# Experts taken four at a time with their 64-row rests side by side, the softplus sum kept in PSUM, two interleaved chains in the head, and a new table of slots

## The chip, the cores and the metric

One core of a Trainium2 chip runs the whole program. The metric is the device time of one execution in microseconds (us), from launch to the end. TensorE does the matrix products (its records are called PE), VectorE is DVE, ScalarE is ACT, GpSimd is POOL, and SyncE (SP) issues most DMAs. All data are 32-bit floats; each matrix product of two such operands is two records in the profile, a transpose is one.

## The reference

Four images (b = 0 to 3) give 192 tokens each of width 192; then comes one Mamba block with a layer norm, and one mixture of 64 experts with a layer norm. Cut to what is computed:

```python
h = patches @ W + b                                    # 4 x 192 tokens x 192
xn = layernorm(h) * ln_w + ln_b
xc, z = split(xn @ in_proj.T)                          # 384 channels each
xs = silu(causal_conv4(xc) + conv_b)
dtp, Bm, Cm = split(xs @ x_proj.T, [12, 64, 64])
dt = softplus(dtp @ dt_proj.T + dt_b)                  # 384 channels
for t in range(192):                                   # 64 states for each channel
    s = exp(dt[t] * A) * s + dt[t] * Bm[t] * xs[t]
    y[t] = sum_over_states(s * Cm[t])
h1 = layernorm(h + h + ((y + xs * D) * silu(z)) @ out_proj.T)
rw = top-8 of softmax(h1 @ router.T), scaled to sum 1  # 64 experts
out = layernorm(h1 + sum_e rw[:, e] * ((silu(h1 @ gate_e) * (h1 @ up_e)) @ down_e))
```

gate_e and up_e are 192 x 64, down_e is 64 x 192. Every expert is computed for every token and weighted with rw, which is zero for most.

## The kernel before, in words

The 384 channels lie in three chunks c of 128 partitions. The 64 states are taken four at a time, so a batch has 16 groups of 3 chunks, 48 **steps**; v counts them over the four batches (0 to 191). The work of a step:

- ACT makes four decays exp(dt * A) (`decay`, L862) up to three steps ahead, and scales the turned u with B (`scale_u`, L875, L879; POOL does one of six, L1209).
- TensorE turns these back into PSUM (`spread`, L584 to L592): two halves e = 0, 1 into the two banks pX, each of which waits until the scan before the last has read it.
- DVE runs the recurrence over time (`scan`, L1086), two instructions for each step.
- POOL multiplies by C (`contract`, L1219), and TensorE adds the result up over the states (`add_y`, L606, L608) two steps later.

Each engine runs an order written out by hand. Beside its own steps a batch carries pieces of its neighbours, as generators with due times in **slots**, two to a step: `front(b + 1)` (embedding, norm, in_proj, convolution, x_proj, dt_proj, softplus) and `tail(b - 1)` (out_proj, norm, router, top 8). Tables such as `PE_AT` or `DVE_EARLY` (for b = 1) hold the slots. The experts of batch b - 1 run in pairs k = 0 to 31; the tables `MOE_STEPS` (batches 0 and 1) and `MOE_LAST` (batch 2) name the step of each pair, so pairs of one batch run on into the first 16 steps of the batch after the next. The experts of the last batch stand alone behind the last step.

A pair is two experts. `gate_up` (L646) makes gate and up: the 192 input rows are two chunks of 96 rows, so four products of 96 rows, 128 output rows and 192 columns (8 records) go into one bank, pG[0] and pG[1] in turn. ACT takes tanh of half the gate (`gate_tanh`, L894), DVE multiplies twice (`gate_product`, L1093, L1096), POOL weighs with rw (`weigh`, L1230), and `down` (L658) adds two products (4 records) into pM. In the last stretch six banks take turns (`ALONE`), and `keep_clock` issues products of zeros where TensorE would stand idle.

The softplus of `front` is max(x, 0) plus a polynomial of degree 8 in exp(-|x|) (L1026, L1030). It runs in PSUM; its sum with vmax goes to SBUF as dt (L1038), and u = dt * xs / 2 is made of two SBUF operands (L1044). `turn_u` (L512) then turns u, and `copy_uT` takes it out. For b = 0 the three chunks go one after the other, two before the first scan and one after it.

## Time and profile before

| What | us |
|---|---|
| Median of 3 runs | 709.76 (709.45 to 712.61) |
| The profiled execution | 710.16 |
| Its span, first to last instruction | 708.3 |
| Head, to the first scan | 31.8 |
| Steps of batch 0 | 31.8 to 166.3 |
| Steps of batch 1, with 22 pairs | 166.3 to 310.6 |
| Steps of batch 2, with 32 pairs | 310.6 to 464.0 |
| Steps of batch 3, with 42 pairs | 464.0 to 620.3 |
| Last stretch: tail, 32 pairs, norm, store | 620.3 to 708.3 |

The stretches are bounded by the start of each batch's first scan. Matmul records overlap each other, so TensorE's work is counted here by the distance from one record's start to the next, not by the duration of one.

### The profile page before, as it was taken

The page shows a single profiled execution, that of the slowest core. Times are in us where ns is not written, and L with a number is a line of the kernel's source. Part 1 is how long each engine was busy: PE and PEld are TensorE (multiplying, and loading weights), DVE is VectorE, ACT ScalarE, POOL GpSimd, SP SyncE. Part 2 cuts the span into 40 slices and gives each one's busy share as a digit, 9 for nine tenths or more (in the row PEclk, how much of TensorE's full clock was granted, in tenths as well). Part 3 has the DMA queues.
Part 4 walks back from the last instruction along what each step waited for, and adds up shares of the span by engine and source line. Part 5 has one row for each costly group of instructions (what it writes and reads, how often), then busy time and mean ns, then how long its engine had stood idle before and what let it go on. Part 6 is the DMA issues. An engine that isn't in the chain of part 4 may idle for free.

```text
span 708.3 us, 14433 instructions
## 1 busy us (share of the span) xinstructions
PE 655.3 (93%) x4724; PEld 619.4 (87%) x4724; DVE 530.6 (75%) x953; ACT 492.3 (70%) x1334; POOL 503.7 (71%) x437
## 2 busy tenths in 40 slices
PE   8789899889889999999999999999989999998996
PEld 8679888788769988889998988899989999998996
DVE  3788868788898879977898789878967766734332
ACT  2589659579999687789698787788868766412111
POOL 0158776579999777788899687888987878723332
PEclk9999999899999999999999999999999999999998
DMA  8401103111124434444174325443086554305771
GB/s 233 148 25 66 46 1 93 45 45 54 48 70 131 134 101 125 141 134 134 58 195 140 113 92 141 144 135 115 21 247 170 147 154 114 115 23 145 209 203 50
DMA packets 50963, 79.86 MB, mean 113 GB/s; under 512 B 7197, under 2 KB 26090, under 8 KB 50890
## 3 DMA queue, kind: packets, MB, share of 16 engines
q1 hardware_dynamic: 49696, 78.59, 37.9%
q8 instruction: 39, 0.64, 0.4%
q10 hardware_dynamic: 1194, 0.35, 0.3%
q14 instruction: 34, 0.28, 0.1%
HBM read 77.93 MB, written 0.98 MB: 111 GB/s over the span
## 4 chain that ended last, share of the span: by engine, by line
PE 53%; ACT 18%; DVE 18%; issue 9%; POOL 1%; DVEq 0%; ACTq 0%; POOLq 0%
PE pG L646 13%; ACT da L862 10%; DVE hs L1086 9%; PE pM L658 8%; PE pX L590 6%; ACT dT L875 4%; PE pX L584 4%; PE pYa L606 3%; PE pYb L606 2%; PE pX L592 2%; PE pX L646 2%; DVE pF L1030 2%; PE pX L586 2%; PE pYa L608 2%; PE pF L521 2%
## 5 line engine op out<-in xcount | busy, mean ns | idle before, releaser
L1219 POOL TENSOR_TENSOR hc<-hs,cb 128x768 f32<-128x768 f32 x192 | 349.8, 1828 | 99.2 <-DVE hs L1086 50.5
L1086 DVE TENSOR_TENSOR_SCAN hs<-da,pX 128x384 f32<-128x384 f32 x384 | 352.7, 944 | 57.9 <-PE pX L592 20.8
L862 ACT ACTIVATE da<-dt,aneg 128x191 f32<-128x191 f32 x768 | 282.1, 446 | 0.0
L646 PE MATMUL pG<-h1T,gu_w 96*128 96x192 f32 x864 | 173.1, 328 | 0.0
L646 PEld LDWEIGHTS pG<-h1T,gu_w 96*128 96x128 f32 x864 | 138.3, 191 | 0.5 <-issue 0.5
L590 PE MATMUL pX<-idn,dT 128*128 128x128 f32 x576 | 113.0, 278 | 16.4 <-DVE hs L1086 14.0
L1230 POOL TENSOR_TENSOR hm<-hm,rwb 128x192 f32<-128x192 f32 x128 | 75.9, 597 | 53.9 <-DVE hm L1096 27.6
L658 PE MATMUL pM<-dn_w,hm 128*96 128x192 f32 x512 | 103.3, 328 | 4.8 <-issue 2.3
L875 ACT ACTIVATE dT<-uT,bt 128x384 f32<-128x384 f32 x192 | 106.9, 607 | 0.8 <-PE pX L586 0.6
L590 PEld LDWEIGHTS pX<-idn,dT 128*128 128x128 f32 x576 | 72.9, 141 | 36.7 <-issue 22.3
L606 PE MATMUL pYa<-idn,hc 128*128 128x128 f32 x512 | 102.5, 282 | 0.8 <-POOL hc L1219 0.4
L894 ACT ACTIVATE hm<-pG 128x192 f32<-128x192 f32 x108 | 34.8, 323 | 87.3 <-PE pG L646 86.8
L658 PEld LDWEIGHTS pM<-dn_w,hm 128*96 128x96 f32 x512 | 78.7, 164 | 7.1 <-issue 6.8
L606 PEld LDWEIGHTS pYa<-idn,hc 128*128 128x128 f32 x512 | 83.1, 199 | 1.5 <-POOL hc L1219 1.0
L592 PE MATMUL pX<-idn,dT 128*128 128x128 f32 x288 | 78.7, 273 | 0.0
L1093 DVE SCALAR_TENSOR_TENSOR hm<-hm,pG 128x192 f32<-128x192 f32 x108 | 36.9, 342 | 51.6 <-ACT hm L894 51.3
L584 PE MATMUL pX<-dT,uT 128*128 128x128 f32 x384 | 65.7, 296 | 10.1 <-DVE hs L1086 8.3
L608 PE MATMUL pYa<-idn,hc 128*128 128x128 f32 x256 | 70.2, 274 | 0.0
L584 PEld LDWEIGHTS pX<-dT,uT 128*128 128x128 f32 x384 | 53.6, 201 | 16.5 <-issue 12.3
L1209 POOL TENSOR_SCALAR dT<-uT,bt 128x384 f32<-128x384 f32 x48 | 59.8, 1246 | 0.0
L606 PE MATMUL pYb<-idn,hc 128*128 128x128 f32 x256 | 51.3, 283 | 0.0
L606 PEld LDWEIGHTS pYb<-idn,hc 128*128 128x128 f32 x256 | 41.9, 199 | 0.0
(174 smaller groups left out, 737.5 us busy)
## 6 DMA issues: line engine op xcount, KB each, us to landing
gu_w<-wgu SPq DMA_DIRECT2D x128, 192.0 KB, 3.8
cb<-c_dram SPq DMA_DIRECT2D x64, 384.0 KB, 4.2
dn_w<-wd SPq DMA_DIRECT2D x128, 96.0 KB, 2.3
rwb<-rw_dram SPq DMA_DIRECT2D x64, 192.0 KB, 3.8
xb<-x SPq DMA_DIRECT2D x4, 192.0 KB, 3.2
inw<-in_w SPq DMA_DIRECT2D x1, 576.0 KB, 4.9
out<-outb SPq DMA_DIRECT2D x4, 144.0 KB, 3.3
outw<-out_w SPq DMA_DIRECT2D x1, 288.0 KB, 6.2
```

The source lines that it names most:

```text
L584: pe.matmul(o[:, a * T:a * T + TA], uT[:, 0, 0, ch], dT[:, slot, 2 * e + a, 0:128], start=True, stop=True, skip_group_check=True)
L590: pe.matmul(o[:, a * T:a * T + TA], dT[:, slot, 2 * e + a, ch], idn[:, 0:128], start=True, stop=True, is_transpose=True, skip_group_check= ...
L592: pe.matmul(pair(o)[:, :, TA:T], dT[:, slot, 4 + e, ch], idn[:, 0:128], start=True, stop=True, is_transpose=True, skip_group_check=True).t ...
L606: pe.matmul(y_sum[c][:, 0:128], hc[:, v % HC, e, 0:TA, a], idn[:, 0:128], start=(first and a == 0), stop=(last and a == 1), is_transpose=T ...
L608: mm = pe.matmul(y_sum[c][:, 128:256], hc[:, v % HC, e, TA:T, :].rearrange("p t a -> p (t a)"), idn[:, 0:128], start=False, stop=last, is_ ...
L646: mm = pe.matmul(o[:, g * 256:g * 256 + T], gu_w[:, kk % ER, c, g, :], h1T[:, mb % 2, c, :], start=(c == 0), stop=(c == 1))
L658: mm = pe.matmul(pM[0:TT, t * E:(t + 1) * E], hm[:, kk % MR, t * TT:(t + 1) * TT], dn_w[:, kk % ER, :], start=(k == 0 and t == 0), stop=(k ...
L862: act.activation(da[:, v % DA, a * T + 1:(a + 1) * T], dt[:, b % 2, c, 1:T], ACT.Exp, scale=aneg[:, c, n:n + 1]).then_inc(s["da_ready"], 1)
L875: act.activation(to, at, ACT.Copy, scale=bt[:, b % 2, n:n + 1]).then_inc(s["dT_act"], 1)
L1086: dve.tensor_tensor_scan(hs[:, v % HS, at], da[:, v % DA, at], pX[(2 * v + e) % XS][:, 0:2 * T], 0.0, ALU.mult, ALU.add).then_inc(s["scan_ ...
L1219: pool.tensor_tensor(hc[:, v % HC].rearrange("p e t a -> p e a t"), hs[:, v % HS].rearrange("p (e a t) -> p e a t", e=2, a=2), cb[:, G % C ...
L1230: pool.tensor_tensor(hm[:, kk % MR, :], hm[:, kk % MR, :], rwb[:, g % 2, k % 4, :], ALU.mult).then_inc(s["hm_ready"], 1)
```

## The change

**Experts.** Two pairs become a quad q = 0 to 15. The 192 input rows are cut into 128 and 64. `gate_main` makes, for each pair a of the quad, gate and up with 128 rows (four products in all). `gate_rest` adds the 64 remaining rows: the rests of pair 0 lie on partitions 0 to 63 and those of pair 1 on 64 to 127, in weights and in h1T alike, and the two pairs write to two different banks. For this h1T holds rows 128 to 191 twice; `tail` makes them with four products instead of two transposes, and the router takes 128 and 64 rows. tanh, the two products of `gate_products` and `weigh` now take both banks, 384 columns, in one instruction. A quad fills pG[0] and pG[1] together, so the next quad's first product waits for the quad before (`hm2_done`); in the last stretch three pairs of banks take turns. Loads are one for a quad, twice as large.

**Slots.** `MOE_STEPS` and `MOE_LAST` count half steps now, `QUAD_AT` holds the offset of each piece of a quad, and most other tables have new numbers. 20 quads instead of 42 pairs lie in the steps of batch 3, 16 in those of batch 2, 12 (their downs 10) in those of batch 1.

**Softplus.** For b > 0 the sum with vmax stays in PSUM, u reads it there, and ACT copies it to dt (`dt_copied`); `turn_u` and the decays of the first group wait for this copy. For b = 0 the chains of chunks 0 and 1 alternate, and chunk 2 runs in SBUF (vabs), its first steps before the first scan and its last four behind it.

**Head of ACT.** aneg, dsk_half and dskip are made after dt_proj's results are taken out, not before.

```diff
-            def gate_up(mb, k, g):
-                kk = mb * PAIRS + k
-                o = gate_bank(mb, k)
-                if g == 0:
...
-                    elif kk >= GS:
-                        pe.wait_ge(s["hm2_done"], kk - GS + 1)
-                for c in range(2):
-                    mm = pe.matmul(o[:, g * 256:g * 256 + T], gu_w[:, kk % ER, c, g, :], h1T[:, mb % 2, c, :],
-                                   start=(c == 0), stop=(c == 1))
+            def gate_main(mb, q, a):
+                qq = mb * QUADS + q
+                if a == 0:
...
+                    elif qq > 0:
+                        pe.wait_ge(s["hm2_done"], qq)
+                for g in range(2):
+                    pe.matmul(gate_banks(mb, q)[:, a, g * 256:g * 256 + T], gu_w[:, qq % ER, 2 * a + g, :],
+                              h1T[:, mb % 2, 0, :], start=(g == 0), stop=False, skip_group_check=True)
+
+            def gate_rest(mb, q):
+                qq = mb * QUADS + q
+                for g in range(2):
+                    for a in range(2):
+                        rows = slice(a * 64, a * 64 + 64)
+                        mm = pe.matmul(gate_banks(mb, q)[:, a, g * 256:g * 256 + T], gu_w[rows, qq % ER, 4 + g, :],
+                                       h1T[rows, mb % 2, 1, :], start=False, stop=True, skip_group_check=True)
+                mm.then_inc(s["gu_done"], 1)
...
+QUAD_AT = dict(gu0=0, gu1=1, gu2=2, tanh=4, gate=5, up=5, weigh=4, dn0=8, dn1=5, load=0)
...
-                    f.done(dve.tensor_tensor(dt[:, p, cs, :], poly, vmax[:, cs, :], ALU.add))
+                    f.done(dve.tensor_tensor(poly, poly, vmax[:, cs, :], ALU.add))
...
-                        ins = dve.scalar_tensor_tensor(u[:, cs, to], dt[:, p, cs, at_t], 0.5, xs[:, p, cs, at_t], ALU.mult,
+                        ins = dve.scalar_tensor_tensor(u[:, cs, to], poly[:, :, at_t], 0.5, xs[:, p, cs, at_t], ALU.mult,
...
+                poly = [pG[1][:, c * T:(c + 1) * T].rearrange("p (c t) -> p c t", t=T) for c in range(2)] + [vabs[:, 2:3, :]]
...
+                        act.activation(dt[:, p, c0:c1, :], softplus(b, c0, c1), ACT.Copy).then_inc(s["dt_copied"], c1 - c0)
...
-                for k in range(2):
+                for t in range(2):
+                    pe.transpose(pF[:, t * TT:(t + 1) * TT], h1[:, b % 2, t, 0:128], idn[0:TT, 0:TT])
+                for r in range(2):
                     for t in range(2):
...
+                        mm = pe.matmul(pF[r * 64:r * 64 + 64, T + t * TT:T + (t + 1) * TT], h1[:, b % 2, t, 128:E],
+                                       idn[0:TT, 0:TT], start=True, stop=True)
```

TensorE in the middle of batch 3 before: idn, dT are a `spread`, idn, hc an `add_y`, h1T, gu_w a gate or up, dn_w, hm a down.

```order
L646 MATMUL pG<-h1T,gu_w 128x192 x2
L590 MATMUL pX<-idn,dT 128x128 x2
L592 MATMUL pX<-idn,dT 128x2x64
L646 MATMUL pG<-h1T,gu_w 128x192 x2
L606 MATMUL pYa<-idn,hc 128x128 x2
L608 MATMUL pYa<-idn,hc 128x128
L658 MATMUL pM<-dn_w,hm 96x192 x4
L646 MATMUL pG<-h1T,gu_w 128x192 x4
```

The same place now, with the four rests (L654) in a row, and the four downs (L671) just ahead of the next quad's first products (L646):

```order
L646 MATMUL pGG<-h1T,gu_w 128x192 x2
L592 MATMUL pXX<-idn,dT 128x128 x2
L594 MATMUL pXX<-idn,dT 128x2x64
L608 MATMUL pYY<-idn,hc 128x128 x2
L610 MATMUL pYY<-idn,hc 128x128
L654 MATMUL pGG<-h1T,gu_w 128x192 x4
L592 MATMUL pXX<-idn,dT 128x128 x2
L594 MATMUL pXX<-idn,dT 128x2x64
L608 MATMUL pYY<-idn,hc 128x128 x2
L610 MATMUL pYY<-idn,hc 128x128
L671 MATMUL pM<-dn_w,hm 96x192 x4
L646 MATMUL pGG<-h1T,gu_w 128x192 x2
```

A gate and an up came and went in every step or so; now a quad's products fall into three half steps and its downs into one.

VectorE at the first scan (hs) before, with chunk 2's whole polynomial behind the scan and in PSUM:

```order
L1086 SCALAR_TENSOR_TENSOR hs<-da,pX 128x384 x2
L1026 TENSOR_SCALAR pG<-vexp 128x192
L1030 SCALAR_TENSOR_TENSOR pG<-pG,vexp 128x192 x8
L1038 TENSOR_TENSOR dt<-pG,vmax 128x192
L1044 SCALAR_TENSOR_TENSOR u<-dt,xs 128x192
L1044 SCALAR_TENSOR_TENSOR u<-dt,xs 128x64
```

And now:

```order
L1092 TENSOR_SCALAR vabs<-vexp 128x192
L1103 TENSOR_TENSOR dt<-pGG,vmax 128x192
L1095 SCALAR_TENSOR_TENSOR vabs<-vabs,vexp 128x192
L1108 SCALAR_TENSOR_TENSOR u<-dt,xs 128x192
L1108 SCALAR_TENSOR_TENSOR u<-dt,xs 128x64
L1095 SCALAR_TENSOR_TENSOR vabs<-vabs,vexp 128x192 x3
L1169 SCALAR_TENSOR_TENSOR hs<-da,pXX 128x384 x2
L1095 SCALAR_TENSOR_TENSOR vabs<-vabs,vexp 128x192 x4
L1103 TENSOR_TENSOR dt<-vabs,vmax 128x192
```

Five of chunk 2's nine steps have moved ahead of the scan, and all of them read two SBUF operands.

## Rows read from the trace of the kernel before

**Rows 1.** Page, part 1: busy us (share of span) and instructions of each engine.

```profile
PE 655.3 (93%) x4724; PEld 619.4 (87%) x4724; DVE 530.6 (75%) x953; ACT 492.3 (70%) x1334; POOL 503.7 (71%) x437
```

**Rows 2.** Windows by stretch: length, busy us (records) per engine, TensorE clock, DMA share, GB/s.

```profile
31.80:166.30 134.50, 118.28 (x921) 110.40 (x919) 111.33 (x157) 103.67 (x307) 96.22 (x67) 0.96 0.14 47
166.30:310.60 144.30, 132.33 (x953) 120.12 (x951) 123.78 (x210) 121.11 (x318) 123.34 (x95) 0.99 0.36 106
310.60:464.00 153.40, 147.07 (x1073) 138.85 (x1074) 130.45 (x235) 125.73 (x333) 128.29 (x108) 1.00 0.44 127
464.00:620.30 156.30, 152.58 (x1108) 148.10 (x1109) 118.77 (x209) 114.82 (x306) 129.08 (x112) 1.00 0.47 135
620.30:708.30 88.00, 78.59 (x494) 76.89 (x492) 30.61 (x101) 15.34 (x44) 24.61 (x47) 0.96 0.45 127
```

**Rows 3.** Chain of waits in 464 to 620.3 us, shares by engine and line.

```profile
by line: PE pG L646 31.0%; PE pM L658 14.1%; PE pX L590 11.1%; ACT da L862 8.3%; DVE hs L1086 6.4%; PE pYa L606 5.5%; PE pX L592 4.9%; PE pYb L606 3.5%; ACT dT L875 3.3%; issue 3.0%; PE pYa L608 2.6%; PE pYb L608 1.7%; ACT dT L879 1.4%; PE 
```

**Rows 4.** Chain of waits, pieces: start us, length us, engine, tile, line, records.

```profile
651.60 1.30 PE pX L646 x8
...
697.83 3.92 PE pM L658 x24
```

**Rows 5.** Windows of TensorE line 646 (gate and up), then of line 658 (down).

```profile
464.00:620.30 156.30, 66.98 (x336) 53.36 (x336) 1.00 0.47 135
...
464.00:620.30 156.30, 32.70 (x167) 25.22 (x168) 1.00 0.47 135
```

**Rows 6.** Timeline, TensorE around 266 us: start, length, line, shapes, records merged.

```profile
265.57 0.27 PE L608 MATMUL pYa<-idn,hc 128*128 128x128 f32 x1
265.77 0.91 PE L500 MATMUL pF<-cd,dtw 13*128 13x192 f32 x4
266.62 0.92 PE L646 MATMUL pG<-h1T,gu_w 96*128 96x192 f32 x4
267.37 0.28 PE L590 MATMUL pX<-idn,dT 128*128 128x128 f32 x1
```

**Rows 7.** Timeline, TensorE around 257 us, B projection in the middle.

```profile
256.14 0.78 PE L476 MATMUL pF<-xpw,xs 128*128 128x64 f32 x6
256.85 0.68 PE L480 MATMUL pF<-xpw,xs 128*64 128x32 f32 x12
257.46 0.33 PE L590 MATMUL pX<-idn,dT 128*128 128x128 f32 x1
```

**Rows 8.** Groups by shape: count, busy us, mean ns, idle before and what ended it.

```profile
L1219 POOL TENSOR_TENSOR hc<-hs,cb 128x768 f32<-128x768 f32 x192 | 349.8, 1828 | 99.2 <-DVE hs L1086 50.5 <-issue 37.8 <-PE pX L586 7.1
...
L1230 POOL TENSOR_TENSOR hm<-hm,rwb 128x192 f32<-128x192 f32 x128 | 75.9, 597 | 53.9 <-DVE hm L1096 27.6 <-DMA rwb<-rw_dram 26.0
...
L1093 DVE SCALAR_TENSOR_TENSOR hm<-hm,pG 128x192 f32<-128x192 f32 x108 | 36.9, 342 | 51.6 <-ACT hm L894 51.3
...
L894 ACT ACTIVATE hm<-pG 128x192 f32<-128x192 f32 x108 | 34.8, 323 | 87.3 <-PE pG L646 86.8
...
L1030 DVE SCALAR_TENSOR_TENSOR pF<-pF,vexp 128x384 f32<-128x384 f32 x24 | 13.3, 553 | 0.3
```

**Rows 9.** Timeline of 124 to 129 us, and the window just behind it.

```profile
124.86 1.82 POOL L1219 TENSOR_TENSOR hc<-hs,cb 128x768 f32<-128x768 f32 x1 [1.99 <-DVE hs L1086]
...
125.07 1.97 DVE L1044 SCALAR_TENSOR_TENSOR u<-dt,xs 128x192 f32<-128x192 f32 x2
...
128.05 1.20 PE L584 MATMUL pX<-dT,uT 128*128 128x128 f32 x4 [1.87 <-DVE hs L1086]
...
127.00:134.00 7.00, 5.95 (x28) 5.98 (x29) 4.01 (x6) 1.73 (x6) 3.66 (x3) 0.52 0.21 56
```

**Rows 10.** Timeline of VectorE and GpSimd around 34 us.

```profile
33.90 3.17 DVE L1030 SCALAR_TENSOR_TENSOR pG<-pG,vexp 128x192 f32<-128x192 f32 x8
...
33.76 1.82 POOL L1219 TENSOR_TENSOR hc<-hs,cb 128x768 f32<-128x768 f32 x1 [8.53 <-DVE hs L1086]
```

**Rows 11.** Timeline of TensorE at 645 us, after the last batch's routing weights.

```profile
645.16 0.86 PE L658 MATMUL pM<-dn_w,hm 128*96 128x192 f32 x4 [2.05 <-issue]
```

More of the change, by code:

```diff
@@ L383, in _ @@
                 load_c(G)
+            moe = [Background(experts(mb)) for mb in range(NB - 1)]
             for b in range(NB):
@@ L403, in _ @@
                     w.rest()
+            moe[NB - 2].rest()
             Background(tail(NB - 1)).rest()
             Background(store(NB - 2)).rest()
-            for k in range(PAIRS):
-                experts(NB - 1, k)
+            Background(experts(NB - 1)).rest()
             Background(store(NB - 1)).rest()
@@ new lines, in gate_ups, with downs @@
+            def gate_ups(mb):
+                for q in range(QUADS):
+                    for a in range(2):
+                        yield quad_at(mb, q, ("gu0", "gu1")[a])
+                        gate_main(mb, q, a)
+                    yield quad_at(mb, q, "gu2")
+                    gate_rest(mb, q)
+            def downs(mb):
+                for q in range(QUADS):
+                    for a in range(2):
+                        yield quad_at(mb, q, ("dn0", "dn1")[a])
+                        down(mb, q, a)
@@ L670, in _ @@
             turn_u(0, (1,))
+            moe = [(Background(downs(mb)), Background(gate_ups(mb))) for mb in range(NB - 1)]
             for b in range(NB):
@@ L678, in _ @@
                     v = b * STEPS + st
-                    pairs = MOE_AT[v]
-                    ahead = [(mb, k + 1) for mb, k in pairs if k + 1 < PAIRS]
                     if v + 1 < NB * STEPS:
@@ L717, in _ @@
                 back_y(NB - 1, (c,))
[L718 removed]
             pe.wait_ge(s["rwT_ready"], NB - 1)
             out_proj(NB - 1, (0, 1))
[L721 to L729 removed]
+            last = Background(tail(NB - 1))
+            last.upto(PE_AT["out_proj"])
+            for w in moe[NB - 2]:
+                w.rest()
+            last.rest()
+            for q in range(EARLY, ALONE):
+                gate_up(NB - 1, q)
+            for q in range(QUADS):
+                down(NB - 1, q, 0)
+                down(NB - 1, q, 1)
+                if q + ALONE < QUADS:
+                    gate_up(NB - 1, q + ALONE)
         @block.scalar
@@ L900, in _ @@
             act.activation(alog[:, :, :], alog[:, :, :], ACT.Exp).then_inc(s["a_exp"], 1)
+            first.upto(SLOTS)
+            act.wait_ge(s["w_embed"], 16 * len(WEIGHTS["w_embed"]))
+            for e in range(2):
+                scale_u(0, e)
             act.wait_ge(s["a_exp"], 1)
@@ L1160, in _ @@
             first.upto(SLOTS - 1)
+            moe = [Background(gate_products(mb)) for mb in range(NB - 1)]
             for b in range(NB):
@@ L1189, in _ @@
                 take_y(NB - 1, c)
-            Background(tail(NB - 1)).rest()
+            last = Background(tail(NB - 1))
+            last.upto(DVE_AT["h1"])
+            moe[NB - 2].rest()
+            last.rest()
             Background(finish(NB - 2)).rest()
-            for k in range(PAIRS):
-                gate_product(NB - 1, k)
+            Background(gate_products(NB - 1)).rest()
             Background(finish(NB - 1)).rest()
@@ L1264, in _ @@
             scale_u(0)
+            moe = [Background(weighs(mb)) for mb in range(NB - 1)]
             for b in range(NB):
@@ L1285, in _ @@
                     x.rest()
-            Background(tail(NB - 1)).rest()
+            last = Background(tail(NB - 1))
+            last.rest()
+            moe[NB - 2].rest()
             Background(finish(NB - 2)).rest()
-            for k in range(PAIRS):
-                weigh(NB - 1, k)
+            Background(weighs(NB - 1)).rest()
             Background(finish(NB - 1)).rest()
```

399 lines of the change are left out of this document (220 added, 179 removed).

## The prediction, made blind

> **What bounds the kernel now.** I read the page's busy times first: TensorE 93% of the span, the others 70 to 75% [rows 1]. A matmul's duration overlaps its neighbours, so this says who to look at, not what a record costs. The cost is in the chain of waits of the last stretch, where TensorE runs alone: 8 gate and up records advance the chain by 1.30 us and 24 down records by 3.92 us [rows 4], so 0.163 us for a record of 192 columns, a pair is 12 x 0.163 = 1.95 us. Then the windows by stretch [rows 2]: TensorE is busy for 118 of 134.5 us in batch 0, 132 of 144.3, 147 of 153.4, 153 of 156.3, and 79 of 88.0 at the end. So batch 3 and the last stretch are TensorE's, and the chain of batch 3 agrees: 45% of it are gate, up and down, some 30% more spread and add_y, only 6% scans and 10% ACT [rows 3]. Batches 1 and 2 are mixed: DVE is busy for 124 and 130 us there, POOL for 123 and 128, so a saving on one engine is worth only a part. In batch 0 there are no experts and the loop spread, scan, spread sets the pace, with losses where one engine holds another up.
>
> **Part 1: the rests side by side.** Before, a quad's gates and ups (two pairs) are 16 records, 2.60 us. Now they are 8 records with 128 rows, 1.30 us, and 8 records with 64 rows. Serial these cost 1.30 again, in two full streams 4 x 0.163 = 0.65. No row has two row halves at work. The nearest is the B projection, whose products go to two halves of the output: 12 records fill 256.85 to 257.46, 0.61 us with the step back to full products [rows 7]. The 6 records ahead of it, which load weights twice as wide, are 0.71 apart in all, with the entry 0.62 without it, some 0.11 each; half as wide would be about 0.055, 0.66 for 12 in series, and 0.75 with the exit. So halves overlap, if not perfectly, and I take two streams with an offset of 0.05. What the narrow form costs at its edges is in the dt projection (13 rows): it starts 0.20 us after a record that is otherwise followed after 0.11, its four records plus the way out take 0.85 instead of 0.65, and the four gate records behind it 0.75 instead of 0.65 [rows 6]. So one visit costs 0.09 + 0.20 + 0.10 = 0.39 us. A quad's rests: 0.65 + 0.05 + 0.39 = 1.09, its gates and ups 2.39 instead of 2.60, **0.21 us saved**; between -0.39 (serial) and 0.65 (full overlap, free edges). I take 0.21 because both its halves come from rows of this kernel.
> The Trainium skill, TensorEngine Tiling (Array Packing), section Tiling Modes, says that tiles work independently but that a change of the tiling mode drains TensorE; rows 6 show such a price at both edges. By the page's factor of two alone a quad would save the full 0.65 and the kernel some 15 us more than I count.
>
> The router and h1T pay for the new layout. The router's four products alternate between 128 and 64 rows, two visits, about 0.8 us, and h1T's lower rows are four half-width products instead of two transposes, one visit and some 0.1 us: **+1.3 us** of TensorE for each of the four tails.
>
> **Part 2: counts by stretch.** Batch 3 had 336 gate records, 42 pairs, and 167 down records [rows 5]. It now has 20 quads: gates and ups 42 x 1.30 = 54.6 becomes 20 x 2.39 = 47.8, downs 27.1 becomes 26.0, tail +1.3: **-6.6 us**, all on the path, as TensorE ends nearly every wait there. Of it some 3.9 are a quad moved into batch 2. Batch 2: 41.6 becomes 38.2, tail +1.3, -2.1 of TensorE. Batch 1: 28.6 becomes 12 x 2.39 = 28.7, tail +1.3, so +1.4.
>
> **Part 3: four at a time on the other engines.** A product of 384 columns with one operand in PSUM takes 0.55 us, of 192 columns 0.34 to 0.35 [rows 8]: 1.10 for a quad instead of 1.39, DVE -0.29, so -4.6 us in batch 2, -3.2 in batch 1. POOL's multiply is 0.60 for 192 and 1.83 for 768 columns, so about 1.0 for 384 instead of 1.2. DVE also stands 51.6 us in front of the first product waiting for ACT's tanh, and ACT 87 us in front of that for TensorE [rows 8]; there are half as many such waits now, with three half steps between the last product and DVE's turn.
>
> **Part 4: softplus.** At 125.07 us the two u instructions take 1.97 us, though no more than 0.6 is work: they started 0.2 us after POOL's contract (124.86, 1.82 us) and the first ends with it [rows 9]. Behind that TensorE stands for 1.87 us, and the clock falls: 0.52 of full speed over 127 to 134 us, that is 1.2 GHz for most of it. Products with a PSUM operand never show this: the 108 instructions of L1093 average 342 ns beside a busy POOL. With u read from PSUM I take 0.35 + 0.22 for chunk 0, -1.3 us, and 0.55 + 0.28 for chunks 1 and 2. In batch 0 the stall and most of the seven slow microseconds go too, another 2: **-3.5** (0 to -6, since another idle moment can drop the clock). In batches 1 and 2 about 2 us of DVE each. Against it: ACT copies dt (0.35 + 0.5 us) and turn_u waits for that copy. Queued behind it on ACT are the copy of uT and the first decays of the next batch; ACT stood idle for about two us there, waiting for the same u, so I count nothing for it (up to 0.9 for each of three fronts).
>
> Batches 1 and 2, then. Batch 2: TensorE -2.1, DVE -6.6, ACT and POOL about -2 each, the chain shared between them: **-4** (-2 to -7). Batch 1: TensorE +1.4, DVE -5.2: **-3** (0 to -6).
>
> **Part 5: the head.** Moving dskip behind cd frees 0.4 us. Alternating chunks 0 and 1 takes a step of 0.28 instead of 0.40 us, but chunk 0's u, on which the first scan waits through turn_u, spread and the decays, comes 0.9 us later, chunk 1's about one us earlier. Chunk 2 has four steps and the sum behind the first scan instead of nine and the sum. But they read two SBUF operands, and POOL's first contract starts at 33.76, with the first of them [rows 10]. As at 125 us DVE would stand until it ends: 1.8 us lost of the 2.0 gained. The head is **0** (-2 to +1).
> The Trainium skill, SBUF — State Buffer, section Who interferes with whom, has DVE and GpSimd share one port pair under an exclusive lock, also for a DVE instruction with two SBUF operands. Rows 9 agree; by this rule, too, most of chunk 2's gain is lost.
>
> **Part 6: the last stretch.** The last two downs leave the way to out_proj (-1.3), and two quads' downs fall into the wait for the norm, though h1T stands behind them and they wait for POOL's weigh (+0.7). Tail +1.3. The first three quads' gates are covered by the wait for the routing weights (TensorE stands 2.05 us before 645.16, [rows 11]), the first weigh is 0.4 longer, then 13 quads save 0.21 each (-2.8). At the end two quads' downs, 2.6 us, cover tanh, two products and a weigh, 0.5 + 1.1 + 1.0 us with four handovers (+0.4). Sum **-1.3** (-3.5 to +1).
>
> **Sum:** 0 - 3.5 - 3 - 4 - 6.6 - 1.3 = -18.4 us. The profiled span of 708.3 becomes 689.9; the profiled execution was 1.9 longer than its span and 0.4 above the median of 709.76, so the median becomes 691.3. The own range is 682 to 701.
>
> **The rivals.**
> *Serial rests.* If 64-row products on different halves don't overlap, a quad costs 2.60 + 0.39 = 2.99, 0.60 more than forecast. Batch 3 pays 20 of these, the last stretch 13, batches 2 and 1 about half of theirs: 12 + 7.8 + 6, so **717**, slower than before. It decides from 0.4 us a quad. For it: no row has row halves; against it: rows 7.
> *One bank pair.* A quad's first products wait until the quad before is multiplied out. Before, a pair had another bank. DVE's last product of a quad stands at half step 5, the next quad's first at 4 or 5. TensorE pays the scan and two products (0.94 + 1.10) less what it has to do itself. In batch 3 four downs (1.30) stand just ahead, with a spread and an add_y (0.34 each), so the wait is near zero while TensorE is late. Where spacing is 5 or DVE is busy with a polynomial it is up to 1.2 us. At a mean of 0.45 over 48 quads it is 21 us: **712**, no gain left.
> *Other engines were the brake.* If batches 1 to 3 follow DVE's saving in full and half of its waits for tanh go, another 14 us: **677**.
> *Only TensorE counts.* The new slots and PSUM sum bring nothing and only batch 3 and the last stretch gain: **701**.
> That the change doesn't do what it says I rule out, as the built order shows 64-row products in fours and 384-column products.
>
> **Chances.** Forecast 0.52, other engines 0.15, only TensorE 0.08, one bank pair 0.12, serial rests 0.13. A measurement of this kernel tells 0.5% from no change: 706.2 to 713.3 is the same. Faster takes the first three and a little of the fourth, 0.77; same 0.09; slower 0.14. The likeliest one gives 691.3 us. Two in ten may stay outside: from 675, past most of the better case, to 712, which leaves out the serial rests and half of the bank's.
>
> **What would show it.** Gate and rest records: starts of a quad's eight rests 0.7 to 0.8 us apart in all, against 1.3 if serial. The window of batch 3 near 150 us, with TensorE still the chain. u in the steps at 0.5 to 0.6 us and no stretch at 1.2 GHz near 127 us. Waits of TensorE's gate line on DVE near zero: tens of us would be the bank. In the last stretch a quad every 3.7 us (3.9 before, 4.3 if serial). Chunk 2's fifth step standing behind the first contract. The forecast falls if the 0.39 of a visit is larger amid other work, or if the waits of the bank pair appear.

## The result and the profile of the kernel after

| | us |
|---|---|
| Kernel before, beside it | 711.52 |
| Kernel after, median of 6 runs | 703.41 (701.46 to 705.41) |
| Ratio | 0.990, 95% interval 0.988 to 0.993 |
| Forecast | 691.3 (675 to 712) |

The sign and the range held. The size did not: 18.4 us of gain were forecast and the medians differ by 8.1, the spans of the two profiled executions by 4.8. The tables below compare these two executions; 3.3 us of what they show as missing is only that the profiled execution of the kernel before lies below its median (710.16 against 711.52) and that of the kernel after above it (705.32 against 703.41). The page of after, part 1, has the columns of [rows 1]:

```profile
PE 645.5 (92%) x4748; PEld 584.1 (83%) x4748; DVE 512.2 (73%) x825; ACT 486.5 (69%) x1276; POOL 494.4 (70%) x373
```

The windows by stretch, bounded as in [rows 2] by the first scan of each batch, the last one by the end of the last scan:

```profile
0.00:33.90 33.90, 29.84 (x181) 27.90 (x182) 15.48 (x52) 11.58 (x32) 2.16 (x10) 0.85 0.64 196
33.90:166.20 132.30, 117.10 (x922) 109.02 (x920) 110.06 (x151) 104.12 (x309) 96.18 (x67) 0.97 0.14 46
166.20:304.20 138.00, 127.66 (x955) 113.77 (x954) 119.82 (x189) 121.06 (x311) 119.74 (x84) 0.99 0.36 109
304.20:453.60 149.40, 141.91 (x1080) 129.20 (x1080) 126.05 (x204) 124.58 (x318) 126.03 (x93) 1.00 0.43 131
453.60:610.90 157.30, 148.52 (x1090) 133.54 (x1088) 113.45 (x165) 111.83 (x281) 126.89 (x91) 0.98 0.44 130
610.90:703.50 92.60, 80.43 (x529) 70.69 (x529) 27.38 (x71) 13.35 (x29) 23.40 (x31) 0.94 0.43 129
```

| Stretch | Before | After | Change | Forecast |
|---|---|---|---|---|
| Head | 31.8 | 33.9 | +2.1 | 0 |
| Batch 0 | 134.5 | 132.3 | -2.2 | -3.5 |
| Batch 1 | 144.3 | 138.0 | -6.3 | -3 |
| Batch 2 | 153.4 | 149.4 | -4.0 | -4 |
| Batch 3 | 156.3 | 157.3 | **+1.0** | -6.6 |
| Last stretch | 88.0 | 92.6 | **+4.6** | -1.3 |

So the shortfall of 13.6 us is 7.6 in batch 3, 5.9 in the last stretch and 2.1 in the head, less 2.0 that the other batches gave beyond the forecast.

**The new wait.** In batch 3 before, TensorE's gate line never waited for DVE. Now it does; this is its group for the bank pair pGG, which serves all quads of batches 0 to 2 and six of the last batch (busy, mean ns of one, idle before it and what ended it):

```profile
L646 PE MATMUL pGG<-h1T,gu_w 128*128 128x192 f32 x432 | 92.4, 341 | 12.2 <-DVE hm L1181 12.2
```

One of these waits in full, in the timeline at the end of batch 3. Columns as in [rows 6]: a quad's rests (L654), its tanh (L926), a scan, its two products (L1178, L1181), and only then the next quad's first gates:

```profile
608.47 0.92 PE L654 MATMUL pGG<-h1T,gu_w 64*128 64x192 f32 x8
...
609.43 0.49 ACT L926 ACTIVATE hm<-pGG 128x384 f32<-128x384 f32 x1 [8.95 <-PE pGG L654]
...
609.94 0.27 PE L610 MATMUL pYY<-idn,hc 128*128 128x128 f32 x1
609.97 0.95 DVE L1169 TENSOR_TENSOR_SCAN hs<-da,pXX 128x384 f32<-128x384 f32 x1 [0.69 <-PE pXX L594]
610.84 0.53 DVE L1178 SCALAR_TENSOR_TENSOR hm<-hm,pGG 128x384 f32<-128x384 f32 x1
611.40 0.55 DVE L1181 TENSOR_TENSOR hm<-hm,pGG 128x384 f32<-128x384 f32 x1
...
612.10 0.56 PE L646 MATMUL pGG<-h1T,gu_w 128*128 128x192 f32 x2 [1.90 <-DVE hm L1181]
```

From the end of the rests to the next gates 2.7 us pass: tanh 0.49, the rest of a scan in DVE's order, 0.53 + 0.55, and the handovers. At most distances of 4 half steps in MOE_LAST TensorE has a spread, an add_y and four downs to do in that time and loses about 0.1 us. It loses 1.4 to 2.1 us, counted from one record's start to the next beyond the usual 0.11, at four places where the downs aren't there or the quad before is late: 35 to 38, 38 to 42, 87 to 90 and 90 to 93. They are 7.6 of the 8.8 us that TensorE loses ahead of gates in batch 3. Behind two of them the granted clock is at 1.2 GHz, at 515.0 to 518.4 and 603.8 to 607.2 us. Two such moments cost 3.3 us: three executions that differ from this one elsewhere have the same batch 3, with the same four losses, and it takes 157.3 us with both moments (downs_later), 155.7 with one (head_in_turn) and 154.0 with none (u_in_sbuf).

The kernel before lost time in batch 3 too, at one place that is gone now, where a down waits for POOL:

```profile
527.00 0.86 PE L658 MATMUL pM<-dn_w,hm 128*96 128x192 f32 x4 [1.50 <-POOL hm L1230]
```

**The last stretch.** TensorE at 624 to 649 us:

```profile
626.00 2.76 PE L671 MATMUL pM<-dn_w,hm 128*96 128x192 f32 x16
...
634.33 0.35 PE L570 MATMUL pF<-idn,wrep 96*64 96x96 f32 x2 [0.64 <-DVE wrep L1226]
...
642.76 2.85 PE L671 MATMUL pM<-dn_w,hm 128*96 128x192 f32 x8 [3.55 <-issue]
...
648.95 1.54 PE L671 MATMUL pM<-dn_w,hm 128*96 128x192 f32 x8
```

The 16 down records of batch 2's last two quads stand ahead of h1T, then the routing weights are turned, and then TensorE is idle for 3.55 us (2.05 before, [rows 11]). The clock is at 1.2 GHz from 641.3 to 648.2 us, so the first eight downs take 2.85 us where later ones take 1.54. The first down comes 31.9 us after the last scan, against 24.9 before [rows 11]. Of these 7.0 us 3.3 lie ahead of out_proj, where a whole quad's 16 gate records and another's 8 down records now stand behind the last scan (before, 9 down records), 2.1 between out_proj and h1T, where 16 down records stand, and 0.7 and 0.8 up to the turned weights and from there to the down. From the first down to the end the kernel is faster, 60.7 against 63.1 us, although the clock was low for 3.4 us only before (646.1 to 649.5 us).

### The profile page after: what moved, and what is told of

Read it like the earlier page. It is cut to its first block, busy times and chain, and to the rows that moved or that the text cites. A ratio compares the mean times of both kernels' runs of the same rounds, so it can differ in the third digit from the quotient of the medians.

```text
span 703.5 us, 13920 instructions
## 1 busy us (share of the span) xinstructions
PE 645.5 (92%) x4748; PEld 584.1 (83%) x4748; DVE 512.2 (73%) x825; ACT 486.5 (69%) x1276; POOL 494.4 (70%) x373
## 4 chain that ended last, share of the span: by engine, by line
PE 69%; ACT 12%; DVE 11%; issue 5%; DMA 1%; POOL 1%; ACTq 0%; DVEq 0%; POOLq 0%
PE pM L671 11%; PE pGG L646 10%; PE pYY L608 9%; PE pXX L592 9%; PE pGG L654 6%; ACT da L892 6%; DVE hs L1169 5%; PE pYY L610 4%; PE pXX L586 4%; PE pXX L594 4%; ACT dT L905 3%; PE pXX L588 2%; PE pF L526 1%; DMA convb<-conv_b 1%; PE pXX L417 1%
## 5 line engine op out<-in xcount | busy, mean ns | idle before, releaser
L1169 DVE TENSOR_TENSOR_SCAN hs<-da,pXX 128x384 f32<-128x384 f32 x384 | 356.7, 947 | 100.8 <-PE pXX L594 72.1
L608 PE MATMUL pYY<-idn,hc 128*128 128x128 f32 x768 | 154.4, 283 | 0.7 <-POOL hc L1308 0.6
L1320 POOL TENSOR_TENSOR hm<-hm,rwb 128x384 f32<-128x384 f32 x64 | 64.0, 1002 | 91.7 <-DVE hm L1181 87.2
L592 PE MATMUL pXX<-idn,dT 128*128 128x128 f32 x576 | 115.2, 282 | 10.9 <-DVE hs L1169 10.0
L608 PEld LDWEIGHTS pYY<-idn,hc 128*128 128x128 f32 x768 | 121.4, 200 | 1.4 <-POOL hc L1308 1.2
L610 PE MATMUL pYY<-idn,hc 128*128 128x128 f32 x384 | 105.2, 274 | 0.0
L646 PE MATMUL pGG<-h1T,gu_w 128*128 128x192 f32 x432 | 92.4, 341 | 12.2 <-DVE hm L1181 12.2
L671 PE MATMUL pM<-dn_w,hm 128*96 128x192 f32 x512 | 97.1, 334 | 3.7 <-issue 3.5
L592 PEld LDWEIGHTS pXX<-idn,dT 128*128 128x128 f32 x576 | 70.4, 142 | 36.0 <-issue 26.0
L926 ACT ACTIVATE hm<-pGG 128x384 f32<-128x384 f32 x54 | 26.4, 488 | 90.6 <-PE pGG L654 90.5
L671 PEld LDWEIGHTS pM<-dn_w,hm 128*96 128x96 f32 x512 | 81.3, 167 | 7.6 <-issue 7.2
L646 PEld LDWEIGHTS pGG<-h1T,gu_w 128*128 128x128 f32 x432 | 71.9, 198 | 16.7 <-issue 16.3
L594 PE MATMUL pXX<-idn,dT 128*128 128x128 f32 x288 | 78.8, 274 | 0.0
L586 PE MATMUL pXX<-dT,uT 128*128 128x128 f32 x384 | 64.9, 293 | 7.9 <-DVE hs L1169 5.6
L586 PEld LDWEIGHTS pXX<-dT,uT 128*128 128x128 f32 x384 | 52.9, 199 | 14.4 <-issue 9.5
L610 PEld LDWEIGHTS pYY<-idn,hc 128*128 128x128 f32 x384 | 58.8, 153 | 0.0
L654 PE MATMUL pGG<-h1T,gu_w 64*128 64x192 f32 x432 | 49.7, 349 | 0.0
L1178 DVE SCALAR_TENSOR_TENSOR hm<-hm,pGG 128x384 f32<-128x384 f32 x54 | 28.8, 533 | 20.5 <-ACT hm L926 20.5
```

The source lines that it names most:

```text
L586: pe.matmul(o[:, a * T:a * T + TA], uT[:, 0, 0, ch], dT[:, slot, 2 * e + a, 0:128], start=True, stop=True, skip_group_check=True)
L592: pe.matmul(o[:, a * T:a * T + TA], dT[:, slot, 2 * e + a, ch], idn[:, 0:128], start=True, stop=True, is_transpose=True, skip_group_check= ...
L594: pe.matmul(pair(o)[:, :, TA:T], dT[:, slot, 4 + e, ch], idn[:, 0:128], start=True, stop=True, is_transpose=True, skip_group_check=True).t ...
L608: pe.matmul(y_sum[c][:, 0:128], hc[:, v % HC, e, 0:TA, a], idn[:, 0:128], start=(first and a == 0), stop=(last and a == 1), is_transpose=T ...
L610: mm = pe.matmul(y_sum[c][:, 128:256], hc[:, v % HC, e, TA:T, :].rearrange("p t a -> p (t a)"), idn[:, 0:128], start=False, stop=last, is_ ...
L646: pe.matmul(gate_banks(mb, q)[:, a, g * 256:g * 256 + T], gu_w[:, qq % ER, 2 * a + g, :], h1T[:, mb % 2, 0, :], start=(g == 0), stop=False ...
```

## Experiments: the side-by-side records

**full_rests.** All rests over 128 rows; like same_half below it computes other values, with the same number of products, banks and waits.

```diff
-                        rows = slice(a * 64, a * 64 + 64)
+                        rows = slice(0, 128)
```

> The eight 64-row rest products of a quad become four products over all 128 rows with the whole rest tile (its values are then another computation, the number of columns, banks and waits is the same): no change of form and no halves side by side, a quad is 12 full records, 1.95 us instead of 2.15. It prices what the narrow form still costs. Theory A: the last stretch 13 x 0.2 = 2.6 us shorter, batch 3 shorter by 1 to 4 us since waits of the bank pair stand beside it, the kernel by 5 to 9 us, to 694 to 698. Theory B (the visits cost more than 0.2 amid other work and ate the gain of batch 3): batch 3 alone shorter by 6 us or more, the kernel by 12 or more.

Measured: 722.02 us (ratio to before 1.018, 1.016 to 1.020), 18.6 us slower than the kernel after. Both expectations were wrong in sign by a slip: four products are eight records, so the quad is 16 full records, 2.60 us, and not 12. The run is the serial quad of before, without the edges of the narrow form.

**same_half.** The same line with `slice(0, 64)`.

> The kernel after with a quad's eight rest records all on the rows 0 to 63 (the second pair's rests are then another computation); number, form and banks stay. Theory A (a record on rows 0 to 63 and one on 64 to 127 work at once, which is the whole saving): the eight are in series, 1.3 us and two edges, a quad of the last stretch every 4.2 to 4.3 us instead of 3.62, the kernel 725 to 745. Theory G (the narrow form is fast by itself): within 3 us of the kernel after.

Measured: 739.88 us (1.043, 1.039 to 1.046), as theory A had it. A quad of the last stretch in the timeline of after, then of full_rests, then of same_half; the distance from one L646 row to the next is the pitch:

```profile
653.95 1.46 PE L646 MATMUL pYY<-h1T,gu_w 128*128 128x192 f32 x8
655.35 0.92 PE L654 MATMUL pYY<-h1T,gu_w 64*128 64x192 f32 x8
656.20 1.54 PE L671 MATMUL pM<-dn_w,hm 128*96 128x192 f32 x8
657.57 1.46 PE L646 MATMUL pGG<-h1T,gu_w 128*128 128x192 f32 x8
```

```profile
663.64 1.46 PE L646 MATMUL pXX<-h1T,gu_w 128*128 128x192 f32 x8
664.95 1.46 PE L654 MATMUL pXX<-h1T,gu_w 128*128 128x192 f32 x8
666.25 1.46 PE L671 MATMUL pM<-dn_w,hm 128*96 128x192 f32 x8
667.54 0.33 PE L646 MATMUL pYY<-h1T,gu_w 128*128 128x192 f32 x1
```

```profile
693.52 1.46 PE L646 MATMUL pYY<-h1T,gu_w 128*128 128x192 f32 x8
694.91 1.56 PE L654 MATMUL pYY<-h1T,gu_w 64*128 64x192 f32 x8
696.41 1.54 PE L671 MATMUL pM<-dn_w,hm 128*96 128x192 f32 x8
697.78 1.46 PE L646 MATMUL pGG<-h1T,gu_w 128*128 128x192 f32 x8
```

Pitches 3.62, 3.90 and 4.26 us. Two halves against one: 0.64 us, which is four records of 0.163, so the halves overlap in full. One half against full rows: 4.26 - 3.90 = 0.36 us, the price of a visit of the narrow form at both edges. The saving is 0.28 us a quad. Over 64 quads that would be 18 us, and 18.6 were measured: over the whole kernel a microsecond of TensorE was worth about a microsecond. By stretch full_rests is longer by 1.6, 4.0, 6.2 and 4.3 us in batches 1, 2, 3 and the last stretch, where 11, 16, 20 and 17 quads would give 3.1, 4.5, 5.6 and 4.8, so in batch 1 it was worth about half.

It also means that the rest of the change, taken together, costs: with a quad at the old 2.60 us, full_rests is 12.8 us slower than before. It is 4.7 us shorter in batch 1 and the same in batch 2, but 7.2 longer in batch 3 and 8.9 longer in the last stretch. Its slots were made for the shorter quad, so this is no pure price.

## Experiments: one pair of gate banks

**before_one_pair.** The kernel before, with this wait alone:

```diff
-                        pe.wait_ge(s["hm2_done"], kk - GS + 1)
+                        pe.wait_ge(s["hm2_done"], kk if kk % 2 == 0 else kk - GS + 1)
```

> The kernel before with one thing added: in front of each even pair of experts TensorE waits until both pairs before it are multiplied out (as if four experts shared one pair of banks), where it waited for the last but one alone. Slots, products and all else stay. Theory A (a shared pair of banks costs TensorE time whatever the products are): 0.3 to 1 us for each of 48 pairs of pairs, 10 to 30 us slower than before, 720 to 740, the most of it in batches 2 and 3. Theory B (the wait hides beside downs, spread and add_y): under 4 us.

Measured: 731.3 us against 710.06 (1.028, 1.021 to 1.036). The gate line, which had no idle time for DVE before, now shows

```profile
L646 PE MATMUL pG<-h1T,gu_w 96*128 96x192 f32 x864 | 176.6, 332 | 20.4 <-DVE hm L1096 20.1
```

20 us of waits, 21 us of time. Batches 1, 2 and 3 are longer by 7.0, 6.9 and 6.8 us, evenly and not mostly in the last two; batch 0 and the last stretch, where the wait doesn't arise, change by 0.4 and -0.2 (the head of that execution was 2.0 longer, though nothing there differs). Theory A holds, theory B falls.

**even_slots.** The kernel after with the quads of the last loop 4 half steps apart throughout, the first one 3 half steps earlier:

```diff
-MOE_LAST = (35, 38, 42, 47, 51, 55, 59, 63, 67, 71, 75, 79, 83, 87, 90, 93)
+MOE_LAST = (32, 36, 40, 44, 48, 52, 56, 60, 64, 68, 72, 76, 80, 84, 88, 92)
-SP_AT = dict(x=31, rw=35, out=38, c=65)
+SP_AT = dict(x=31, rw=32, out=38, c=65)
```

> Only the slots of the last loop's quads change: first products at half steps 32, 36, ... 92 instead of 35, 38, 42, 47, ... 87, 90, 93, and the load of the routing weights at 32 instead of 35. Theory A (one pair of gate banks: where two quads stand 3 half steps apart TensorE waits about 2 us for the second product of the quad before, 7.8 us at four places, and the clock falls to half behind two of them, 3.4 us): the waits in front of the gate line go, the slow moments near 515 and 604 us too, batch 3 from 157.3 to about 149, the kernel to about 695. Theory B (TensorE's work or the narrow records amid other work are the brake, the waits are only where slack collects): waits move elsewhere, under 2 us gained.

Measured: 694.76 us (0.980, 0.978 to 0.983), 8.6 us faster than after by two tables of numbers alone. The gate line and the windows of batch 3 and the last stretch:

```profile
L646 PE MATMUL pGG<-h1T,gu_w 128*128 128x192 f32 x432 | 90.8, 336 | 7.4 <-DVE hm L1181 7.4
```

```profile
452.30:605.70 153.40, 148.99 (x1109) 134.64 (x1107) 114.57 (x166) 111.81 (x281) 127.18 (x92) 0.99 0.45 137
605.70:693.90 88.20, 77.69 (x513) 67.99 (x510) 26.36 (x68) 13.34 (x29) 22.87 (x31) 0.94 0.44 130
```

Batch 3 gains 3.9 us, not the 8 expected. TensorE's losses ahead of the gates fall from 8.8 to 3.3 us (one of 2.1 us is left), one of the two slow moments is gone, and batch 3 now holds 3 us more of TensorE's work, 1109 records in place of 1090, which the last stretch no longer has: it gains 4.4 us, nearly all of it ahead of the first down (27.3 us after the last scan in place of 31.9). The loss that is left stands behind the first quad, now at a distance of 4: no downs stand there either, and its products come 0.7 us later on DVE than those of other quads. So the 2.1 us between the first two quads of the kernel after is not shown to be the short distance; the other three losses went with it.

**tight_slots.** The opposite: `MOE_LAST = (35, 38, 43, 46, 51, 54, 59, 62, 67, 70, 75, 78, 83, 86, 89, 93)`.

> The same 16 quads of the last loop from half step 35 to 93 as in the kernel after, but nine of the fifteen distances are 3 half steps (four before), five are 5. Theory A: each 3 costs a wait of 1.5 to 2 us in front of the gate line and the 5 gives only part back: batch 3 longer by 4 to 9 us and the clock low more often, the kernel 708 to 713. Theory B (only the amount of work counts, which is the same between the same ends): within 1.5 us of the kernel after.

Measured: 706.83 us (0.996, 0.993 to 0.998; 702.23 to 709.09), 3.4 above the kernel after. (The table has eight distances of 3, where the kernel after has three, six of 5 and one of 4, and not nine and five as expected.) The profiled execution, 704.57, was one of the faster ones. Its batch 3 takes 159.3 us, 2.0 more, though it had no slow moment at all (3.3 us fewer lost to that). TensorE's losses ahead of the gates rise from 8.8 to 10.3 us. Six of the short distances stand in mid batch, each behind a 5, and cost 0.84 us each: there the four downs still stand just ahead. The distances of 5 show no loss. So the direction holds, the 1.5 to 2 us for each 3 do not. By chance the run shows what the clock is worth, too: its TensorE stood for 3.42 us ahead of the last stretch's first down and no slow moment followed. The stretch took 88.0 us in place of 92.6; 2.0 of this lie ahead of the first down, and behind it 58.2 us pass in place of 60.7.

## Experiments: the last stretch

**downs_later.** The last two quads' downs from ahead of h1T to behind the router and the first gates.

```diff
                     for q in range(EARLY):
                         gate_up(b, q)
+                    for w in moe[NB - 2]:
+                        w.rest()
...
-            for w in moe[NB - 2]:
-                w.rest()
             last.rest()
```

> TensorE's last two quads of downs of batch 2 move from behind the last out_proj, where they stand ahead of h1T and wait 1.9 us for POOL's multiply behind the norm, to behind the router and the first gates of batch 3, where TensorE waits for the routing weights. Theory A (their place delays h1T): router end about 2 us earlier, first down of batch 3 and the end 2 to 2.5 us earlier, the kernel 701. Theory C (the wait for the routing weights or the clock takes it back): under 0.8 us.

Measured: 704.85 us (0.994, 0.992 to 0.996), no gain. The timeline of TensorE:

```profile
631.38 2.84 PE L673 MATMUL pM<-dn_w,hm 128*96 128x192 f32 x16
634.06 0.33 PE L572 MATMUL pF<-idn,wrep 96*64 96x96 f32 x2
...
642.01 1.24 PE L673 MATMUL pM<-dn_w,hm 128*96 128x192 f32 x3 [3.10 <-issue]
```

The router was 2.2 us earlier, but the downs now hold up the turn of the routing weights, which were ready at 632.0: 634.06 against 634.33. The delay had only moved.

**fill_wait** and **fill_14.** The kernel after with products on spare data where TensorE is idle:

```diff
             for q in range(EARLY, ALONE):
                 gate_up(NB - 1, q)
+            pe.wait_ge(s["rwT_ready"], NB)
+            keep_clock(pF, 28)
```

(14 instead of 28 in fill_14.)

> The kernel after with 28 products on spare data, about 3.1 us, behind the last stretch's third quad of gates, where TensorE stands 3.6 us for the first routed product (641 us) and its clock is at half over the 6.9 us from 641.3 us on. Theory A (the idle moment drops the clock and the drop costs up to half of its length): no slow moment near 641 us, the last stretch 2 to 3.4 us shorter, the kernel 700 to 701.5. Theory F (first down is set by the transfer of the routing weights and POOL, the slow records are covered): within 0.7 us.

> The kernel after with 14 products on spare data (28 records, 3.1 us) behind the third quad's gates of the last stretch. With twice as many the clock stayed up and the last stretch was no longer, though its first down came 2.7 us later. Theory A (the fallen clock near 641 us costs 2.6 us): first down no later than in the kernel after, no slow moment there, last stretch 90 us, the kernel 700.5 to 701.5. Theory F: within 0.7 us of 703.4.

Measured: fill_wait 704.45 us (0.990, 0.986 to 0.994). The 28 products are 56 records, which took 6.5 us and not 3.1, and the first down came 34.5 instead of 31.9 us after the last scan. Yet the last stretch took 92.7 us, as without. The clock stayed up and gave back the 2.6 us that the fill had cost. fill_14, with the length that was meant, 701.62 us (0.988, 0.986 to 0.991):

```profile
638.21 3.39 PE L417 MATMUL pF<-warm 128*128 128x128 f32 x28
641.47 0.70 PE L671 MATMUL pM<-dn_w,hm 128*96 128x192 f32 x3
```

The last stretch is 89.6 us, 3.0 shorter. The intervals of the two kernels' ratios overlap, so the windows show this gain and the medians alone would not.

**last_reordered.** Downs behind the turned weights; ACT and DVE take batch 3's first products ahead of batch 2's closing norm; 6 filling products.

```diff
-            for w in moe[NB - 2]:
-                w.rest()
             last.rest()
+            for w in moe[NB - 2]:
+                w.rest()
...
+            keep_clock(pF, 6)
...
-            Background(finish(NB - 2)).rest()
-            Background(gate_products(NB - 1)).rest()
+            ahead = Background(gate_products(NB - 1))
+            ahead.upto(quad_at(NB - 1, 0, "up"))
+            Background(finish(NB - 2)).rest()
+            ahead.rest()
```

> The kernel after with only the last stretch's order changed: TensorE does h1T, the router, the first gates and the turn of the routing weights, and batch 2's last two quads of downs behind these; ACT and DVE take batch 3's first products before batch 2's closing norm; 6 products on spare data ahead of the first down. Theory A (the downs ahead of h1T held up the routing weights, for 2.1 us, and moving them to between router and weights only moved the delay): the first down 2 us earlier than in the kernel after, with the clock up another 2: last stretch 88 to 89, the kernel 699 to 700. Theory F (transfer of the weights or POOL's norm of batch 2 sets the first down): within 1 us of 703.4.

Measured: 699.71 us (0.986, 0.984 to 0.989). The last stretch takes 89.4 us. The first down comes 31.2 us after the last scan, 0.7 and not 2 earlier. POOL's first multiply says why, in the kernel after and in last_reordered:

```profile
641.67 2.90 POOL L1320 TENSOR_TENSOR hm<-hm,rwb 128x384 f32<-128x384 f32 x3 [4.31 <-DMA rwb<-rw_dram]
```

```profile
638.72 2.90 POOL L1326 TENSOR_TENSOR hm<-hm,rwb 128x384 f32<-128x384 f32 x3 [2.59 <-DMA rwb<-rw_dram]
```

In both it waits for the transfer of the routing weights. They were turned 2.1 us sooner after the last scan, 21.4 against 23.4 us, but from there to the multiply 8.8 us pass instead of 7.3. The reason is SyncE's order. It stores the weights (L355) behind the load of a quad's down weights (L330), and that load waits for the downs that last_reordered has moved behind the turn. SyncE in last_reordered, where ACT has the weights ready at 630.67 us, and then in the kernel after, where they are ready at 635.05:

```profile
631.63 0.33 SPq L330 DMA_DIRECT2D dn_w<-wd  x1
632.01 0.47 SPq L355 DMA_DIRECT2D rw_dram<-rwT  x1
```

```profile
635.07 0.47 SPq L355 DMA_DIRECT2D rw_dram<-rwT  x1
```

So 1.3 of the 1.5 us pass before the store is issued; from its issue to the multiply it is 6.7 and 6.6 us. The other 2.5 of the 3.2 us is the clock, which stayed up.

## Experiments: softplus, the head, and all together

**u_in_sbuf.** The sum of batches 1 to 3 goes to SBUF again, without ACT's copy.

```diff
-                    f.done(dve.tensor_tensor(poly, poly, vmax[:, cs, :], ALU.add))
+                    f.done(dve.tensor_tensor(dt[:, p, cs, :], poly, vmax[:, cs, :], ALU.add))
...
-                        ins = dve.scalar_tensor_tensor(u[:, cs, to], poly[:, :, at_t], 0.5,
+                        ins = dve.scalar_tensor_tensor(u[:, cs, to], dt[:, p, cs, at_t], 0.5,
```

> The kernel after with the softplus sum of batches 1 to 3 written to SBUF again and u made from it (two operands in SBUF, as before), ACT's copy of dt left out and its waiters on u_ready. Theory A (as in the prediction): u stands behind POOL's contract again, batch 0 longer by 1 to 3.5 us, batches 1 and 2 by 0 to 2 each, the kernel 705 to 709. Theory D (the copy and the wait for it cost what the port had cost): within 1 us of the kernel after.

Measured: 707.74 us (0.996, 0.993 to 0.999), 4.3 more than the kernel after. u in batch 1, in u_in_sbuf and then in the kernel after:

```profile
269.39 1.98 DVE L1076 SCALAR_TENSOR_TENSOR u<-dt,xs 128x192 f32<-128x192 f32 x2
```

```profile
269.98 0.49 DVE L1080 SCALAR_TENSOR_TENSOR u<-pF,xs 128x192 f32<-128x192 f32 x2
```

The stall is back in batches 1 and 2, which are longer by 3.5 and 4.8 us. That is more than the 1.5 us of the stall itself, because DVE's products of a quad come behind u, and TensorE's next gates wait for them. Here are these gates in batch 1, in u_in_sbuf and then in the kernel after:

```profile
273.41 1.62 PE L646 MATMUL pGG<-h1T,gu_w 128*128 128x192 f32 x4 [3.29 <-DVE hm L1177]
```

```profile
272.50 1.45 PE L646 MATMUL pGG<-h1T,gu_w 128*128 128x192 f32 x4 [1.81 <-DVE hm L1181]
```

The clock is at 1.2 GHz from 272.8 to 279.6 us (after: to 276.1), and in batch 2 from 426.4 to 433.2 (after: not at all). So the run prices the stall together with the shared pair of banks and the clock. In batch 0 the stall is not back: there u takes 0.49 us in both, at 122.5 us, and batch 0 takes 131.8 against 132.3. There the new slots had already moved u away from POOL's contract. (Batch 3 is 3.3 us shorter in this run, about what its two slow moments of the kernel after are worth; neither is there.)

**head_in_turn.** The three chunks in turn and in PSUM:

```diff
+                for c in range(NC):
+                    if c == 2:
+                        yield SLOTS + 1
+                    for n in range(DEG + 1):
+                        horner(f, poly[c], 0, slice(c, c + 1), n)
...
+                    first_dt(f, c)
+                    first_u(f, c)
```

> The kernel after with batch 0's chunks of softplus in turn and all in PSUM as before: chunk 1 behind chunk 0, chunk 2's nine steps behind the first scans. Theory A (alternating trades chunk 0's u for chunk 1's and chunk 2 stands behind POOL's first contract): the first scan 0.5 to 1 us earlier, chunk 2's scan no later than now, the time within 1 us of the kernel after. Theory E (the interleaved head is worth what it costs in instructions): 1.5 us or more slower.

Measured: 701.97 us (0.986, 0.982 to 0.990). Chunk 2 around the first scans, in the kernel after and in head_in_turn:

```profile
35.89 3.09 DVE L1095 SCALAR_TENSOR_TENSOR vabs<-vabs,vexp 128x192 f32<-128x192 f32 x4
```

```profile
34.48 3.17 DVE L1095 SCALAR_TENSOR_TENSOR pGG<-pGG,vexp 128x192 f32<-128x192 f32 x8
```

Four steps on two SBUF operands beside POOL's contract take as long as eight in PSUM. The first scan is at 32.4 against 33.9 us and chunk 2's at 41.6 against 42.6. The interleaved head is worth nothing; by the time alone the two kernels can't be told apart, as the intervals of their ratios overlap.

**combined.** even_slots, head_in_turn and last_reordered.

> The kernel after with the even distances of four half steps (even_slots), the head in turn (head_in_turn) and the reordered last stretch (last_reordered). Theory A: gains of 8.6, 1.4 and 3 to 4 us add up but for the clock's share counted twice: 688 to 692, faster than both kernels, and near the forecast. If the gains share one cause: above 693.

Measured: **692.45 us** (690.55 to 692.84; ratio 0.975, 0.973 to 0.978), faster than both kernels, and between the two expectations (688 to 692, above 693), so the three gains add up nearly but not quite. Its windows of batch 3 and the last stretch, where the clock no longer falls until 687.5 us:

```profile
451.60:603.40 151.80, 147.39 (x1109) 133.27 (x1107) 114.63 (x166) 111.86 (x281) 127.24 (x92) 1.00 0.46 138
603.40:688.70 85.30, 76.70 (x525) 67.18 (x523) 26.63 (x68) 13.46 (x29) 22.93 (x31) 0.99 0.44 134
```

5.5 and 7.3 us less than in the kernel after, 12.8 of the 14.8 us between the spans.

## Why the forecast was off, point by point

- **Side by side: right.** A visit was put at 0.39 us and is 0.36; the offset of 0.05 is nothing; 0.21 us a quad was forecast, 0.28 is saved. The forecast said every 3.7 us, it is 3.62. Serial rests, at 0.13, are ruled out. That rival was also priced too low: half of 28 quads at 0.60 is 8.4 us and not 6, and same_half, which is this rival, measured 739.88 and not 717.
- **Batch 3: the step that failed.** "-6.6 us, all on the path, as TensorE ends nearly every wait there" held for the work but not for the order it stands in. The wait for the shared pair of banks was priced in the rival and at zero in the sum, with the reason that "four downs (1.30) stand just ahead, with a spread and an add_y". That is true at a distance of 4 half steps in mid batch, where the loss is 0.1 us. The rival looked for its losses at a distance of 5, which shows none, and not at the distances of 3, which MOE_LAST had in plain sight. Put together from the runs: gates at 0.28 us saved a quad -8.2, downs -2.4 (152 records lie in the window, 19 quads and not 20), the tail +1.3, taken from the forecast, 8.8 us of losses ahead of gates, 3.3 for the two slow moments, and -1.7 for the wait at 527 us that is gone. That is +1.1, and +1.0 was measured. The rival's price for waits in all quads, 21 us, is what before_one_pair measured, though on another order and with waits that are evenly spread. Its forecast of 712 was too high: in the kernel after the gate line waits 12.2 us in all.
- **Last stretch: the second step that failed.** -1.3 was forecast and +4.6 came. The two quads' downs "fall into the wait for the norm" with 0.7 against them; they ended 2.2 us after h1 was there. One more quad of gates (2.3 us) stands beyond the last scan, behind the bank wait above, where the forecast had -1.3 for two downs that leave. And no term had the clock: with a pause of 3.55 in place of 2.05 us it is low for 6.9 us instead of 3.4. fill_wait and fill_14 put the whole 6.9 at 2.6 to 3 us, so against the kernel before this is some 1 to 1.5. That -2.4 was measured from the first down on, near the -2.8 forecast for 13 shorter quads, is chance: where the clock stayed up (tight_slots, fill_wait, fill_14, last_reordered) this part takes 58.1 to 58.2 us, 5.0 less than before.
- **Batches 1 and 2: -7 forecast, -10.3 measured.** Batch 2 is where it was put; batch 1, at -6.3, is just past its bound of -6. Its +1.4 of TensorE counted 12 quads, as the slots have them, but only 11 lie in the window, ahead of batch 2's first scan (88 records of L654); 2.4 us fewer, which come back as the one more quad of the last stretch. "About 2 us of DVE each" for softplus was too little for this kernel: 3.5 and 4.8 us by u_in_sbuf, bank wait and clock included. ACT's copy, counted at nothing, shows no cost beside that.
- **Batch 0: -3.5 forecast, -2.2 measured.** The slow seven microseconds at 127 us went, as said, but 3.4 of them came back at 146 us; and the cause was the new place of u, not its operand.
- **Head: 0 forecast, +2.1 measured**, just past its bound. The loss of chunk 2's steps behind the contract came as forecast. The rest is a clock at 1.2 GHz from 23.5 to 33.8 us (28.3 to 31.7 before) and a start of in_proj 1 us later in that execution. The nine experiments with the same head began the first scan at 32.1 to 34.3 us, and before_one_pair, with the head of before, at 33.8 in place of 31.8, so most of it is scatter.
- **A reading.** The prediction gave ACT 10% of batch 3's chain; da and dT are 13% there [rows 3]. Nothing was built on it.

Not settled: why the clock falls at one pause and not at another of the same length. In tight_slots batch 3 waits more and has no slow moment. The pause ahead of the last stretch's first down is 3.55, 3.10 and 3.08 us in after, downs_later and even_slots, with the clock low for 6.9 us; 2.96, 2.90, 2.43, 2.05 and 1.88 in u_in_sbuf, head_in_turn, full_rests, before and before_one_pair, with 3.4 us; and 3.42 in tight_slots and 1.56 in same_half, with none.

## What to carry to other kernels

When units get larger, a resource that they share is held longer. Write down the cycle of that resource (here rests, tanh, scan, two products, 2.7 us) and hold it against every distance in the order, the smallest first: the mean says nothing, and four bad places cost 7.6 us, where twenty better quads had brought 5.6. Look as well at what the engine finds to do in that time: a distance of 3 with four products just ahead cost 0.84 us, one without them 2.1. In a kernel that TensorE bounds, price each new idle moment twice, once for itself and once for the clock behind it.

## What the runs showed of the hardware

Records on rows 0 to 63 and on rows 64 to 127 ran in full overlap: 0.64 us less for eight of 192 columns, of 1.30. Entering and leaving that form cost 0.36 us with eight records between. A pause of 3.55 us came with 6.9 us at 1.2 GHz, a pause of 2.05 with 3.4, another of 3.42 with none; filling it with products whose results are not used gave 3 us back, and an overlong filling cost no more than it gave. Two multiplies on SBUF operands took 1.98 us beside POOL's multiply of 1.82, and 0.49 with one operand in PSUM.
